# Values of a batch: a transpose of its q in place of a second product with x, in an attention and expert kernel

## The chip, the cores and the metric

One core of a Trainium2 chip. The metric is the time of one execution on the device in microseconds (us); three runs of the kernel before gave 274.42, 275.49 and 275.49, median 275.49.

## The reference

For each of 16 batches x is a 128 x 256 matrix (D features, T tokens). Keys, queries and values are the same projection q of x, in eight heads of 16 features; a 0/1 mask acts on the keys and on the rows. The attention's result is routed to one of eight experts and added to x.

```python
xt = jnp.transpose(x, (0, 2, 1))
q = xt @ Wq.T
qh = q.reshape(B, T, NH, dk).transpose(0, 2, 1, 3)
scores = scale * jnp.einsum('bhqd,bhkd->bhqk', qh, qh)
logits = (scores * cmask + (1.0 - cmask) * NEG) * rmask
attn = jax.nn.softmax(logits, axis=-1)
ctx = jnp.einsum('bhqk,bhkd->bhqd', attn, qh)
...
out = ctx @ Wo.T
...
logits = jnp.einsum('th,eh->te', x, router_w)     # x: the attention's result
top_vals, top_idx = jax.lax.top_k(logits, TOP_K)
...
act = jax.nn.silu(gate) * up                      # of the best expert
out_e = jnp.einsum('eti,ehi->eth', act, down_w)
```

## The kernel before

The program has one hand-written instruction list per engine. Everything is float32 except the scores: the masked q (`qm`) is split into three bfloat16 parts, and six products of parts, stacked along the contraction (`stack`, 96 rows for the maxima, 99 with the mask and the negated maximum), give float32 scores.

Work is a pipeline over 20 steps s, each with eight heads h. In step s TensorE (PE) does, head by head, the scores of batch s for its row maxima (`scores_for_max`, L504), the scores of batch s-2 for the exponential (`scores_for_exp`, L516), the products of batch s-2 and s-3 with the values (`apply_probs`, L528), and single pieces in between: at h = 2 the turning of the maxima of batch s-1 (`turn_max`, L493) and the projection of batch s+3 (`project_q`, L474); at h = 3 the turning of batch s-3's products (`turn_products`, L539); at h = 4 **the values of batch s** (`project_v`, L482); at h = 5 the context of batch s-3 (`turn_context`, L550); at h = 7 its output projection (L558).

VectorE (DVE) reduces each head's scores to maxima (`reduce_max`, L808), with two PSUM banks in turn, copies the turned maxima (L815), finds the best expert (L833 to L844, from step 4) and normalizes batch s-3 (`normalize`, L822 and L824, at h = 4). ScalarE (ACT) does the exponentials (L687) and most copies out of PSUM: q (`copy_q`, L672, at h = 2), values (`copy_v`, L680, at h = 5), products (L694), context and hidden rows. GpSimd (POOL) makes the parts of batch s+3 (`make_parts`, L266 to L277) and, before them in a step, splits the maxima of batch s-1 (`split_max`, L285, L287). SP's queue loads x (L365) and the mask rows for POOL (`load_cond`, L372), issues 8 of the 12 copies of parts into a stack (L377, `stack_parts`), the mask rows of a stack (L408) and further loads; ACT's queue issues the other 4.

q and values are two products with the same weights in two layouts: `project_q` holds the weights and streams x, so q stands with features on partitions; `project_v` holds x and streams the weights `wv_sb`, so values stand with tokens on partitions. Both read `x_sb`, a ring of NX = 6 batches whose slots are free when the values are made. `q_sb` has two slots. PE's list, per head:

```python
if h == 2:
    if there(s - 1):
        turn_max(s - 1)
    if there(s + 3):
        project_q(s + 3)
if h == 3 and there(s - 3):
    turn_products(s - 3)
if h == 4 and there(s):
    project_v(s)
```

Before the steps a start of its own runs: PE projects batches 0, 1 and 2; DVE masks batch 0 out of PSUM itself (L788, signalled by `first_masked`), splits it (L790 to L796, `first_hi`, `first_parts`), fills the constant rows of all stacks (L783) and makes the masks (L801, L802); ACT copies q of batch 1, issues its six parts of stack 0 (`stack_first`), copies q of batch 2 and issues its four parts of stack 1. After the steps come a routing part and 23 tiles of the experts with gathered rows (L594 to L646), which the change doesn't touch.

## Time and profile before

| | us |
|---|---|
| median of three runs (lowest, highest) | 275.49 (274.42, 275.49) |
| the profiled execution, its own time | 276.2 |
| its span | 274.4 |
| mean granted clock of TensorE, share of full speed | 0.954 |
| busy: PE, its weight loads, DVE, ACT, POOL | 231.6, 133.9, 145.5, 134.1, 116.3 |
| attention, steps 0 to 19 | 12.4 to about 176 |
| routing and experts | about 177 to 274 |

The span is what the profile shows between the first and the last instruction; the profiled execution's own time lies 1.8 us above it. Busy times overlap, and a busy PE isn't PE at its peak, since matmuls are pipelined and their ends modelled. The chain of waits goes back from the last instruction, at each step to what released it, or to the instruction ahead of it on its engine.

### The profile page before, as it was taken

The page shows a single profiled execution, that of the slowest core. Times are in us where ns is not written, and L with a number is a line of the kernel's source. Part 1 is how long each engine was busy: PE and PEld are TensorE (multiplying, and loading weights), DVE is VectorE, ACT ScalarE, POOL GpSimd, SP SyncE. Part 2 cuts the span into 40 slices and gives each one's busy share as a digit, 9 for nine tenths or more (in the row PEclk, how much of TensorE's full clock was granted, in tenths as well). Part 3 has the DMA queues.
Part 4 walks back from the last instruction along what each step waited for, and adds up shares of the span by engine and source line. Part 5 has one row for each costly group of instructions (what it writes and reads, how often), then busy time and mean ns, then how long its engine had stood idle before and what let it go on. Part 6 is the DMA issues. An engine that isn't in the chain of part 4 may idle for free.

```text
span 274.4 us, 5235 instructions
## 1 busy us (share of the span) xinstructions
PE 231.6 (84%) x1607; PEld 133.9 (49%) x1607; DVE 145.5 (53%) x366; ACT 134.1 (49%) x318; POOL 116.3 (42%) x213
## 2 busy tenths in 40 slices
PE   3379999999999999999999999411899999798980
PEld 1144645664665565556655644201555555455540
DVE  3887666776777777677767722390132222122230
ACT  1111466777677777667776788400332333232310
POOL 4776436633542443254101000156256666636441
PEclk9999999999999999999999999955899999989996
DMA  6655557557656665766557110004424444414210
GB/s 171 166 150 127 133 138 191 139 153 195 198 133 196 196 176 141 210 179 159 141 154 203 35 53 30 20 20 114 122 74 120 109 119 135 115 58 129 84 36 0
DMA packets 45067, 34.45 MB, mean 126 GB/s; under 512 B 5916, under 2 KB 43055, under 8 KB 45040
## 3 DMA queue, kind: packets, MB, share of 16 engines
q1 hardware_dynamic: 31408, 20.74, 27.9%
q0 software_dynamic: 2944, 8.24, 10.5%
q10 hardware_dynamic: 10688, 5.13, 7.3%
q8 instruction: 14, 0.23, 0.3%
q14 instruction: 13, 0.11, 0.1%
HBM read 16.97 MB, written 7.28 MB: 88 GB/s over the span
## 4 chain that ended last, share of the span: by engine, by line
PE 58%; DVE 14%; DMA 10%; issue 8%; POOL 6%; ACT 2%; ACTq 0%; POOLq 0%; DVEq 0%
PE bank L504 11%; PE bank L528 11%; DMA got<-rows_dram,take_i 9%; PE bank L516 8%; PE bank L626 6%; DVE row_max L808 6%; PE bank L550 4%; PE bank L558 4%; PE bank L474 3%; POOL out L352 3%; PE bank L646 2%; DVE ctx_sb L824 2%; PE bank L482 2%; PE bank L617 2%; PE bank L644 2%
## 5 line engine op out<-in xcount | busy, mean ns | idle before, releaser
L808 DVE TENSOR_REDUCE row_max<-bank 128x2 f32<-128x512 f32 x128 | 87.7, 690 | 36.9 <-PE bank L504 36.6
L687 ACT ACTIVATE probs<-bank 128x512 f32<-128x512 f32 x128 | 76.1, 598 | 35.8 <-PE bank L516 33.3
L504 PE MATMUL bank<-stack 96*128 96x256 bf16 x256 | 53.5, 298 | 6.6 <-DMA stack<-parts 3.7
L516 PE MATMUL bank<-stack 99*128 99x256 bf16 x256 | 50.2, 278 | 0.2
L528 PE MATMUL bank<-probs,v_sb 128*32 128x256 f32 x512 | 40.7, 391 | 0.2 <-ACT probs L687 0.2
L504 PEld LDWEIGHTS bank<-stack 96*128 96x128 bf16 x256 | 22.4, 104 | 34.1 <-issue 18.3
L352 POOL DMA_INDIRECT out<-y_sb,put_i x23 | 23.2, 1008 | 29.9 <-DVE y_sb L954 24.0
L946 DVE SCALAR_TENSOR_TENSOR act_sb<-silu,got,bank 128x176 f32<-128x176 f32 x23 | 9.2, 398 | 48.4 <-ACT silu L768 48.4
L626 PE MATMUL bank<-gu_sb,gotT 128*128 x92 | 33.7, 491 | 0.0
L266 POOL TENSOR_TENSOR qm<-q_sb,cond_all 128x256 f32<-128x256 f32 x15 | 10.9, 725 | 47.3 <-ACT q_sb L672 47.3
L516 PEld LDWEIGHTS bank<-stack 99*128 99x128 bf16 x256 | 24.5, 99 | 7.3 <-issue 2.5
L762 ACT COPY gotT<-bank 128x256 f32<-128x256 f32 x23 | 8.6, 373 | 38.3 <-PE bank L617 38.3
L356 POOL DMA_INDIRECT got<-rows_dram,take_i x23 | 22.5, 980 | 9.2 <-issue 6.7
L617 PE MATMUL bank<-ident,got 128*128 128x128 f32 x46 | 10.5, 313 | 11.2 <-DMA got<-rows_dram,take_i 11.1
L626 PEld LDWEIGHTS bank<-gu_sb,gotT 128*128 128x128 f32 x92 | 16.3, 198 | 5.8 <-issue 1.1
L474 PE MATMUL bank<-x_sb,wq_sb 128*128 128x256 f32 x32 | 14.1, 530 | 5.2 <-DMA wq_sb<-in_wqT 3.5
L768 ACT ACTIVATE silu<-bank 128x176 f32<-128x176 f32 x23 | 7.3, 318 | 22.5 <-PE bank L626 22.5
L954 DVE TENSOR_TENSOR y_sb<-bank,got 128x256 f32<-128x256 f32 x23 | 9.8, 425 | 13.8 <-PE bank L646 13.8
L528 PEld LDWEIGHTS bank<-probs,v_sb 128*32 128x32 f32 x512 | 10.2, 108 | 13.9 <-issue 9.9
L646 PE MATMUL bank<-dn_sb,actT 48*128 x46 | 16.2, 433 | 0.0
L672 ACT COPY q_sb<-bank 128x256 f32<-128x256 f32 x15 | 5.6, 373 | 20.1 <-issue 10.1
L294 POOL TENSOR_TENSOR earlier<-earlier,onehot 128x8 bf16<-128x8 bf16 x16 | 3.2, 198 | 27.3 <-DVE onehot L844 27.3
(111 smaller groups left out, 295.4 us busy)
## 6 DMA issues: line engine op xcount, KB each, us to landing
stack<-parts SPq DMA_DIRECT2D x126, 64.0 KB, 2.2
stack<-parts ACTq DMA_DIRECT2D x66, 64.0 KB, 2.1
gu_sb<-in_guT SPq DMA_DIRECT2D x8, 352.0 KB, 3.9
rows_dram<-h_sb SPq DMA_DIRECT2D x16, 132.5 KB, 2.1
x_sb<-in_x SPq DMA_DIRECT2D x16, 128.0 KB, 3.7
rows_dram<-in_x SPq DMA_DIRECT2D x16, 128.0 KB, 3.0
cond_all<-in_cond SPq DMA_DIRECT2D x12, 128.0 KB, 3.8
dn_sb<-in_dnT SPq DMA_DIRECT2D x4, 256.0 KB, 3.7
```

The costliest lines, as they stand in the source:

```text
L352: g.indirect_dma_start(out_rows, bass.IndirectOffsetOnAxis(ap=put_i[:, m:m + 1], axis=0), y_sb[c][:, :], None, bounds_check=TOK - 1, oob_i ...
L356: g.indirect_dma_start(got[c][:, :], None, rows_dram[:, :], bass.IndirectOffsetOnAxis(ap=take_i[:, n:n + 1], axis=0)).then_inc(got_in[c], 16)
L474: t_.matmul(bank[Q][:, 0:T], wq_sb[:, :], x_sb[:, b % NX, :], start=True, stop=True).then_inc(q_done, 1)
L504: mm = t_.matmul(bank[h % 2][:, q * T:(q + 1) * T], stack[k][0:ROWS, 0, h, q * P:(q + 1) * P], stack[k][0:ROWS, 1, h, :], start=True, stop ...
L516: mm = t_.matmul(bank[2 + h % 2][:, q * T:(q + 1) * T], stack[k][0:ROWS2, 0, h, q * P:(q + 1) * P], stack[k][0:ROWS2, 1, h, :], start=True ...
L528: mm = t_.matmul(bank[PV][c * VC:(c + 1) * VC, g * T:(g + 1) * T], v_sb[:, b % NV, k, HG * g + c, :], probs[:, HG * g + c, k, :], start=(k ...
L550: mm = t_.matmul(bank[POST][:, k * P:k * P + CX], ctx_sb[:, k, :], turn_rt[:, k, :], start=(k == 0), stop=(k == NT - 1), skip_group_check= ...
L617: mm = t_.transpose(bank[0][:, k * P:(k + 1) * P], got[c][:, at:at + P], ident[:, :])
L626: mm = t_.matmul(bank[1 + m2][:, 0:I2], gotT[:, m2, k, :], gu_sb[:, k, bass.ds(e, 1), :].rearrange("p a i -> p (a i)"), start=(k == 0), st ...
L646: t_.matmul(bank[4 + m2][:, 0:T], actT[0:IR, m2, 1, :], dn2_sb[:, bass.ds(e, 1), :].rearrange("p a t -> p (a t)"), start=False, stop=True) ...
L687: a.activation(probs[:, h, :, :].rearrange("p k t -> p (k t)"), bank[2 + h % 2][:, 0:NT * T], ACT.Exp, scale=float(DK) ** -0.5).then_inc(e ...
L808: v.tensor_reduce(row_max[:, b % 2, :, h:h + 1], bank[h % 2][:, 0:NT * T].rearrange("p (q k) -> p q k", q=NT), AX.X, ALU.max).then_inc(max ...
```

## The change

`project_v` and its weights go. In its place `turn_values(b)`, at the same h = 4, turns the 128 x 256 q of batch b, which is in SBUF, with two transposes against the identity, into the same PSUM columns. Since q orders its features head-minor (c h) and not head-major as the values did, `copy_v` reads PSUM in the order `(k c h)`. q now has to stay from its projection (step b-3) to its turning (step b): `q_sb` gets NQ = 6 slots, `x_sb` goes from six to four, and its slots are free when q is projected. Batch 0's q, which only DVE read out of PSUM before, must now be in SBUF too: ACT's list gets `copy_q(0)` ahead of `copy_q(1)`, with a wait for `first_masked`, and `project_q(1)` waits for that copy where it waited for `first_masked`.

```diff
 NV = 3
-NX = 6
+NX = 4
+NQ = 6
 NCOND = 4
-def adaln_ffn(nc, x, cond, wqT, wvT, woT, routerT, guT, dnT, out):
+def adaln_ffn(nc, x, cond, wqT, woT, routerT, guT, dnT, out):
     B, D, T = x.shape
...
         x_sb = sb("x_sb", [P, NX, T])
-        q_sb = sb("q_sb", [P, 2, T])
+        q_sb = sb("q_sb", [P, NQ, T])
         qm = sb("qm", [P, 2, T])
...
                 k, r = b % 2, b % NPARTS
-                pool.wait_ge(q_copied, b)
+                pool.wait_ge(q_copied, b + 1)
                 pool.wait_ge(cond_all_in[b % NCOND], 16 * (b // NCOND + 1))
                     pool.wait_ge(first_parts, 2)
-                g.tensor_tensor(qm[:, k, :], q_sb[:, k, :], cond_all[:, b % NCOND, :], ALU.mult).then_inc(qm_made, 1)
+                g.tensor_tensor(qm[:, k, :], q_sb[:, b % NQ, :], cond_all[:, b % NCOND, :], ALU.mult).then_inc(qm_made, 1)
                 pool.wait_ge(qm_made, b)
...
             if b >= NX:
-                eng.wait_ge(v_done, b - NX + 1)
+                eng.wait_ge(q_done, b - NX + 1)
             eng.dma_start(x_sb[:, b % NX, :], x[b]).then_inc(x_in[b % NX], 16)
...
                     pe.wait_ge(wq_in, 16)
-                elif b == 1:
-                    pe.wait_ge(first_masked, 1)
                 else:
-                    pe.wait_ge(q_copied, b - 1)
+                    pe.wait_ge(q_copied, b)
                 t_.matmul(bank[Q][:, 0:T], wq_sb[:, :], x_sb[:, b % NX, :], start=True, stop=True).then_inc(q_done, 1)
-            def project_v(b):
+            def turn_values(b):
+
+                pe.wait_ge(q_copied, b + 1)
                 if b == 0:
-                    pe.wait_ge(wv_in, 16)
+                    pe.wait_ge(consts_made, 2)
                 else:
                 for k in range(NT):
-                    mm = t_.matmul(bank[VM][:, T + k * P:T + (k + 1) * P], x_sb[:, b % NX, k * P:(k + 1) * P], wv_sb[:, :],
-                                   start=True, stop=True)
+                    mm = t_.transpose(bank[VM][:, T + k * P:T + (k + 1) * P], q_sb[:, b % NQ, k * P:(k + 1) * P],
+                                      ident[:, :])
                 mm.then_inc(v_done, 1)
...
                     if h == 4 and there(s):
-                        project_v(s)
+                        turn_values(s)
                     if h in (5, 6) and there(s - 2):
...
                 act.wait_ge(q_done, b + 1)
-                if b >= 3:
-                    act.wait_ge(qm_made, b - 2)
-                a.copy(q_sb[:, b % 2, :], bank[Q][:, 0:T]).then_inc(q_copied, 1)
+                if b == 0:
+                    act.wait_ge(first_masked, 1)
+                if b > NQ:
+                    act.wait_ge(qm_made, b - NQ)
+                if b >= NQ:
+                    act.wait_ge(v_done, b - NQ + 1)
+                a.copy(q_sb[:, b % NQ, :], bank[Q][:, 0:T]).then_inc(q_copied, 1)
             def copy_v(b):
...
                 a.copy(v_sb[:, b % NV, :, :, 0:DK],
-                       bank[VM][:, T:2 * T].rearrange("p (k h c) -> p k h c", k=NT, h=NH)).then_inc(v_copied, 1)
+                       bank[VM][:, T:2 * T].rearrange("p (k c h) -> p k h c", k=NT, h=NH)).then_inc(v_copied, 1)
             def exponential(b, h):
...
             load_cond(act, 2)
-            act.dma_start(wv_sb[:, :], wvT).then_inc(wv_in, 16)
             load_cond(act, 3)
             act.dma_start(cond_sb[:, :], cond).then_inc(cond_in, 16)
+            copy_q(0)
             copy_q(1)
...
     data = {
-        "x": x, "cond": cond_2048, "wqT": wqT, "wvT": np.asarray(L0_cond_Wq).T, "woT": L0_cond_Wo.T, "routerT": L0_ffn_router_w.T,
+        "x": x, "cond": cond_2048, "wqT": wqT, "woT": L0_cond_Wo.T, "routerT": L0_ffn_router_w.T,
         "guT": np.concatenate([L0_ffn_gate_w.transpose(0, 2, 1), L0_ffn_up_w.transpose(0, 2, 1)], axis=2),
```

On ACT, at the start, the kernel before has

```order
L721 DMA wv_sb<-in_wvT 128x128
L372 DMA cond_all<-in_cond 128x256
L723 DMA cond_sb<-in_cond 16x256
L672 ACT_TABLE_LOAD
L672 COPY q_sb<-bank 128x256 [waits q_done]
L377 DMA stack<-parts 16x8x256 [waits first_hi]
```

and the changed one

```order
L371 DMA cond_all<-in_cond 128x256 x4
L725 DMA cond_sb<-in_cond 16x256
L675 ACT_TABLE_LOAD [waits first_masked]
L675 COPY q_sb<-bank 128x256 [waits q_done] x2
L376 DMA stack<-parts 16x8x256 [waits first_hi]
```

There are two copies of q (batches 0 and 1) where there was one (batch 1), one load less, and the table load has a wait ahead of it.

On PE, at the start, before (L474 projects q, L504 is scores, `first_masked` DVE's first operation):

```order
L474 MATMUL bank<-x_sb,wq_sb 128x256 [waits wq_in,x_in0]
L474 MATMUL bank<-x_sb,wq_sb 128x256 [waits first_masked,x_in1]
L474 MATMUL bank<-x_sb,wq_sb 128x256 [waits q_copied,x_in2]
L504 MATMUL bank<-stack 128x256 [waits stack_in0]
L504 MATMUL bank<-stack 128x256 x3
```

and now:

```order
L471 MATMUL bank<-x_sb,wq_sb 128x256 [waits wq_in,x_in0]
L471 MATMUL bank<-x_sb,wq_sb 128x256 [waits q_copied,x_in1]
L471 MATMUL bank<-x_sb,wq_sb 128x256 [waits q_copied,x_in2]
L503 MATMUL bank<-stack 128x256 [waits stack_in0]
L503 MATMUL bank<-stack 128x256 x3
```

Nothing has moved; the second projection waits for ACT's copy in place of DVE's product.

On PE in step 1, from the scores of h = 4 to those of h = 5, before:

```order
L504 MATMUL bank<-stack 128x256 [waits max_done]
L504 MATMUL bank<-stack 128x256
L482 MATMUL bank<-wv_sb,x_sb 128x128 [waits max_copied]
L482 MATMUL bank<-wv_sb,x_sb 128x128
L504 MATMUL bank<-stack 128x256 [waits max_done]
L504 MATMUL bank<-stack 128x256
```

and now:

```order
L503 MATMUL bank<-stack 128x256 [waits max_done]
L503 MATMUL bank<-stack 128x256
L481 MATMUL bank<-ident,q_sb 128x128 [waits max_copied,q_copied]
L481 MATMUL bank<-ident,q_sb 128x128
L503 MATMUL bank<-stack 128x256 [waits max_done]
L503 MATMUL bank<-stack 128x256
```

The place and the count of issued matmuls are the same; a transpose is issued as a matmul against the identity.

## Rows read from the trace of the kernel before

**Rows 1.** The page: busy time by engine, and the chain that ended last by engine.

```profile
PE 231.6 (84%) x1607; PEld 133.9 (49%) x1607; DVE 145.5 (53%) x366; ACT 134.1 (49%) x318; POOL 116.3 (42%) x213
...
PE 58%; DVE 14%; DMA 10%; issue 8%; POOL 6%; ACT 2%; ACTq 0%; POOLq 0%; DVEq 0%
```

**Rows 2.** The chain of waits, 80 to 110 us: start us, us, what.

```profile
88.06 0.69 DVE row_max L808
...
97.58 0.69 DVE row_max L808
...
99.81 0.44 DVE ctx_sb L824
```

**Rows 3.** Timeline, 97 to 101.5 us: start us, us, engine, line, operation, count [idle before].

```profile
98.48 0.61 PE L482 MATMUL bank<-wv_sb,x_sb 128*128 128x128 f32 x4
...
100.29 0.73 PE L550 MATMUL bank<-turn_rt,ctx_sb 128*128 128x136 f32 x4 [0.20 <-DVE ctx_sb L824]
...
101.50 0.60 ACT L687 ACTIVATE probs<-bank 128x512 f32<-128x512 f32 x1 [1.07 <-PE bank L516]
```

**Rows 4.** Timeline, step 13.

```profile
136.98 0.42 DVE L824 TENSOR_TENSOR ctx_sb<-bank,rsum 128x256 f32<-128x256 f32 x1
...
137.49 0.73 PE L550 MATMUL bank<-turn_rt,ctx_sb 128*128 128x136 f32 x4
```

**Rows 5.** The chain of waits, steps 2 and 3.

```profile
33.28 0.85 PE bank L482 x4
...
34.14 0.22 PE bank L504 x2
...
41.07 0.44 PE bank L539 x4
...
41.95 0.45 PE bank L482 x4
```

**Rows 6.** Instructions of L482 and L539: duration ns min/median/max, first and last start.

```profile
L482 PE MATMUL bank<-wv_sb,x_sb x64: 273/275/422, 17.4 to 153.5; 128*128 128x128 f32 x64
...
L539 PE MATMUL bank<-ident,pv_sb x64: 270/272/330, 40.9 to 173.4; 128*128 128x128 f32 x64
```

**Rows 7.** Timeline, the first 15 us.

```profile
4.12 1.28 ACT L672 ACT_TABLE_LOAD   x1 [4.12 <-issue]
...
5.80 1.19 PE L474 MATMUL bank<-x_sb,wq_sb 128*128 128x256 f32 x2 [1.10 <-DVE qm L788]
...
7.03 0.37 ACT L672 COPY q_sb<-bank 128x256 f32<-128x256 f32 x1 [1.62 <-PE bank L474]
...
10.19 0.67 POOL L277 TENSOR_TENSOR parts<-rest,parts 128x256 bf16<-128x256 f32 x1
...
12.43 1.03 PE L504 MATMUL bank<-stack 96*128 96x256 bf16 x4 [3.69 <-DMA stack<-parts]
...
13.21 1.41 DVE L802 CAST mask<-cond_sb 16x2048 bf16<-16x2048 f32 x1
...
13.62 1.52 POOL L273 TENSOR_TENSOR rest<-qm,parts 128x256 f32<-128x256 f32 x1
```

**Rows 8.** Timeline, PE in steps 1 and 2.

```profile
22.25 0.10 PEld L493 LDWEIGHTS bank<-ident_b,max_parts 128*16 128x16 bf16 x2 [0.41 <-POOL max_parts L287]
...
27.77 0.64 PE L516 MATMUL bank<-stack 99*128 99x256 bf16 x2
...
30.36 1.22 PE L474 MATMUL bank<-x_sb,wq_sb 128*128 128x256 f32 x2
```

**Rows 9.** Timeline of SP's queue, then DMA issues (KB each, us to landing).

```profile
18.63 5.33 SPq L377 DMA_DIRECT2D stack<-parts  x8
...
24.08 2.00 SPq L408 DMA_DIRECT2D stack<-mask  x3
...
x_sb<-in_x SPq DMA_DIRECT2D x16, 128.0 KB, 3.7
...
stack<-mask SPq DMA_DIRECT2D x16, 8.0 KB, 2.0
```

More of the change, by code:

```diff
@@ L90, in adaln_ffn @@
         wq_sb = sb("wq_sb", [P, P])
-        wv_sb = sb("wv_sb", [P, P])
         wo_sb = sb("wo_sb", [P, P])
@@ L166, in adaln_ffn @@
         wq_in = sem("wq_in")
-        wv_in = sem("wv_in")
         wo_in = sem("wo_in")
```

## Prediction

> **What bounds the kernel now.** I read the page first [rows 1]: PE is busy for 84% of the span and holds 58% of the chain that ended last, DVE 14%. That invites "two of four PE passes fewer in each batch is a gain". A share is an average over stages, so I went on to the chain of waits in order of time, stage by stage. The attention part has three regimes (h counts the heads; step s scores batch s for its maxima, turns the values of batch s at h = 4, exponentiates batch s-2, normalizes batch s-3).
>
> *Steps 4 to 12.* From the scores of h = 3 on, the chain leaves PE for DVE: a maximum, the routing operations, a maximum, the reciprocal and the normalization L824, and only then goes back to PE with L550; there are nine such passages, 9.5 us apart (88.06, 97.58), and one, from 97.58 to 99.81 + 0.44 = 100.25, stands in [rows 2]. The product under change, L482, lies inside it, at 98.48, and PE then waits for ctx_sb at L550 [rows 3]. *Steps 13 to 15* (no L474 any more): the chain runs through L482, but ctx_sb is finished at 136.98 + 0.42 = 137.40, just before L550 begins at 137.49 [rows 4]. *The ramp, steps 0 to 3*: L482 is on the chain in each, three times with 0.85 us (the third at 33.28) and then at 41.95 with 0.45 [rows 5]. Between these two PE's pace doubles: the lower level of its clock (1.2 GHz) up to about 33.9, the upper (2.4 GHz) from there.
>
> **Fewer passes.** L482 left 64 records for 32 issued matmuls, two passes each; L539, a transpose of the same type and shape, left 64 for 64 issued [rows 6]. So a batch goes from four passes to two, at 0.11 us a pass (0.45 and 0.44 for four in [rows 5]): 0.22 us less, 3.5 us of PE work over 16 batches. By regime:
> - Steps 4 to 12: 0. DVE covers it; PE's wait before L550, 0.20 now, grows to some 0.4. Were that cover gone, it would be worth 9 x 0.22 = 2.0.
> - Steps 13 to 15: the DVE chain is next in line after 137.49 - 137.40 = 0.09, less the 0.04 that a handover takes (100.25 to 100.29 in [rows 2, 3]): 0.05 each, 0.15 in all; bounds 0 and 0.66.
> - Step 3: 0.22; no routing work is ahead of its ctx_sb yet.
> - Steps 0, 1, 2: half of 0.85, 0.43 each, 1.28 in all, if nothing else holds PE up.
>
> By itself that would be 1.65 us. Here I weigh a rule. The transposes of L539 take 272 ns in the median, and four of them cover 0.44 at 41.07, where L482's passes cover as much at the upper pace; nothing slows around them [rows 5, 6]. The Trainium skill ("TensorE: Matmul & The Clock Gate", Part 4) says that the full clock doesn't engage for transposes; this trace, where they stand amid matmuls, doesn't show that, so I keep 0.22. What the rule would do is a rival below.
>
> **The copy out of PSUM** (L680) now reads with a step of eight elements. No row of ACT reads so; a gain is bounded by nothing on the chain (0), and ACT waits 1.07 us before the next exponential behind it [rows 3], so up to a microsecond more costs 0 too. Taken at 0. The dropped load of wv_sb frees an issue slot on ACT before 4.1, with nothing behind it to profit: 0. The x ring of four waits for a projection three steps back, the q ring for values turned three steps back: 0.
>
> **The start.** Here something is added. The copy of batch 0's q is put ahead of batch 1's on ACT, with a wait for DVE's first_masked, and in the order of the changed kernel that wait stands ahead of the table load. Before, the table load ran at 4.12, in idle time, for 1.28 [rows 7]. Now it begins only when L788 has ended, at about 5.7 (the 5.80 of PE's second L474 waited for the same), and ends at 7.0; the copy of batch 0 ends at 7.4. PE, which now waits for it, starts batch 1's L474 at 7.54 in place of 5.80; batch 1's copy follows 1.23 later, as before: 8.77 in place of 7.03. **A shift of 1.74 us.** Queued behind it:
> - ACT's six stack loads of batch 0. The first scores, 12.43, move to 14.17. But DVE works on the masks (L802) until 13.21 + 1.41 = 14.62 [rows 7], and the first maximum moves from about 14.6 to 14.85 only: 0.3.
> - POOL's parts of batch 1, finished 10.86 (L277, 10.19 + 0.67), would come at 12.6. But a POOL operation beside DVE's mask work is stretched: L273 takes 1.52, from 13.62 on, where its like takes 0.67 [rows 7]. The last operation of batch 1 now meets this, and I put its end at 13.8, a little after L802's start at 13.21: 2.95 late.
> - SP's queue. It issues eight parts of batch 1, four small loads, eight parts of batch 2 (18.63 to 23.96) and the masks from 24.08 without a pause [rows 9], and inherits 2.95. The first mask is issued at 27.0 and, 2.0 later, has landed at 29.0. PE wants it for the first L516, at 27.77 [rows 8].
> - Parts of batch 2, again stretched by L802, come 1.2 late; ACT's copy of batch 3 stands behind two of their loads, POOL's parts of batch 3 behind that copy, and the split of the maxima and L493 (22.25, [rows 8]) behind those: about 23.5. Less 0.43 for step 1 that is 0.8 late at L516, under the mask's 1.3. What steps 0 and 1 gained is lost in these waits.
>
> So at the first L516 the program is 29.05 - 27.77 = 1.3 us late. Bounds: 0.8 (POOL isn't stretched, SP inherits 1.74 only) and 2.4 (x of batch 5, issued at 29.0, lands 3.7 later [rows 9], at 32.7, and L474 of step 2, wanted at 30.36 + 1.3 = 31.7, waits for it). I take 1.3: the masks' own row carries it, and x was wanted 4.2 after its issue (26.1 to 30.36), which even the slow landing met.
>
> **Sum** against the profiled execution, 276.2 (span 274.4 and 1.8 around it): +1.3 for the start, -0.43 for step 2, -0.22 for step 3, 0 for nine steps, -0.15 for the last three: +0.5, 276.7. This assumes that the clock rises at the same place in PE's work. The median of the runs is 275.49, 0.7 under this execution, so on their scale the forecast is 276.0.
>
> **Rivals.**
> *Slower: the clock rises later still.* Before its pace doubled, PE worked nearly without a gap from the first L516 at 27.77 on. Now it has two new holes of about a microsecond, ahead of 23.5 and of 29. If the rise slips 2 to 4 us past 33.9 + 1.3 = 35.2, each microsecond of PE work at the lower pace loses half: +1 to +2 on top, 277 to 278, say 277.5. It decides once the rise is later than 37. Against: from 29.05 on PE is as full as before, and the rise may also come at 33.9 as before, which gives back 0.4 (275.6). A late x of batch 5 (+1.1, 277.1) ends in the same region.
> *Faster: the start is swallowed.* If table load, POOL and SP catch up before 27.8, all 1.65 stay: 275.5 - 1.65 = 273.8. For it: the masks give the first scores 1.4 of cover. Against: SP has no pause in which to catch up [rows 9].
> *Faster: warm steps gain after all*, 0.22 in nine steps: 276.0 - 2.0 = 274.0. Against: PE waits for ctx_sb there already [rows 3].
> *The clock falls at the turned values.* Of the 9.5 us of a step PE carries all but the passage, 9.5 - 2.7 = 6.8; at the lower pace one step alone costs as much again, so 282 or more. By the skill's Part 4 this would be the likely case. L539's rows speak against it.
> *The change doesn't halve the passes.* Then 0.8 isn't gained: 276.8.
>
> **Chances.** Forecast 0.46 (own range 275.3 to 276.9); later clock or late x 0.27; start swallowed 0.12; warm gain 0.08; clock falls 0.03; passes not halved 0.04. The range, 274.2 to 278.0, leaves out the clock's fall, most of the swallowed start and the far end of the late clock, some 0.18. A difference within 0.5% (1.38 us) is no change here. Faster by more: about half of the two faster cases, 0.12. Slower: most of the late clock, the fall, the tail of the forecast, 0.29. Same: the rest, 0.59.
>
> **What would show it.** Right: the table load at 5.7; L474's second start at 7.5; first scores at 14.2; POOL's last part of batch 1 done at 13.8; L493's first at 23 to 24; the first L516 near 29; 32 records of the turned values in place of 64; steps between 50 and 130 still 9.5 long; PE's wait before L550 up by 0.2. Wrong: a step of 9.4 or less, a first L516 before 28, or a table load that still runs at 4.

## The result, and the profile after

The changed kernel takes 276.08 us (median of 20 runs, 274.40 to 279.48); the kernel before, over 20 runs, 274.03 (272.05 to 275.49). Ratio 1.0079, interval 1.005 to 1.0108: **slower by 2.2 us**, 1.4 to 3.0 (this ratio leaves out one slow execution of the changed kernel). The forecast of 276.0 lies on the measured time through two errors that cancel: it started from 275.49, the median of the three runs then shown and also the highest of all 20, and added 0.5, where 2.2 was lost.

The page after, busy time and the chain that ended last, as in [rows 1]:

```profile
PE 226.6 (82%) x1575; PEld 128.3 (47%) x1575; DVE 145.7 (53%) x366; ACT 133.3 (49%) x319; POOL 116.4 (42%) x213
...
PE 48%; DVE 12%; DMA 12%; POOL 10%; issue 9%; SPq 4%; ACT 3%; ACTq 1%; POOLq 0%; DVEq 0%
```

PE is busy 5.0 us less and carries ten points less of the chain; POOL and SP's queue carry 8 more. The work left PE, and other things took its place in the chain, most of them in the start and the steps just after it. The turned values and their copy out of PSUM, one line each (duration ns min/median/max):

```profile
L481 PE MATMUL bank<-ident,q_sb x32: 270/273/421, 17.7 to 155.1; 128*128 128x128 f32 x32
...
L683 ACT COPY v_sb<-bank x16: 363/365/372, 19.7 to 156.3; 128x256 f32<-128x256 f32 x16
```

32 records in place of 64, 273 ns where [rows 6] have 275 for the product and 272 for a transpose. The strided copy costs nothing: 365 ns in the median, 366 before.

**The start.** Timeline of the changed kernel, answering to [rows 7]:

```profile
5.62 1.28 ACT L675 ACT_TABLE_LOAD   x1 [5.62 <-DVE qm L791]
...
7.43 1.19 PE L471 MATMUL bank<-x_sb,wq_sb 128*128 128x256 f32 x2 [2.76 <-ACT q_sb L675]
...
8.66 0.37 ACT L675 COPY q_sb<-bank 128x256 f32<-128x256 f32 x1 [1.38 <-PE bank L471]
...
11.62 1.22 DVE L804 TENSOR_SCALAR mask<-cond_sb 16x2048 bf16<-16x2048 f32 x1
11.82 1.54 POOL L276 TENSOR_TENSOR parts<-rest,parts 128x256 bf16<-128x256 f32 x1
...
14.15 1.03 PE L503 MATMUL bank<-stack 96*128 96x256 bf16 x4 [3.79 <-DMA stack<-parts]
```

The table load stands behind DVE's L791, batch 1's copy is 1.63 us later than in [rows 7], and POOL's last part of batch 1, beside the mask work, takes 1.54 us where it took 0.67. It ends at 13.36 (10.86 before). SP's queue takes the delay on to the first L515, the first scores for the exponential (in [rows 8, 9]: L493 22.25, mask 24.08, L516 27.77):

```profile
23.27 0.38 PE L492 MATMUL bank<-ident_b,max_parts 128*16 128x128 bf16 x2 [1.41 <-POOL max_parts L286]
...
27.22 1.84 SPq L407 DMA_DIRECT2D stack<-mask  x3
...
28.63 0.61 PE L503 MATMUL bank<-stack 96*128 96x256 bf16 x2 [0.62 <-DMA stack<-parts]
...
29.19 0.58 PE L515 MATMUL bank<-stack 99*128 99x256 bf16 x2
```

The last wait ahead of L515 is that of L503, 0.62 us for the last stacked part of batch 2, which landed at 28.59. The mask, which the prediction named, landed at 29.06 and would by itself have allowed 29.1. Both come from SP's queue.

**Where the 1.3 us of the start grew.** Timeline of PE after, from the sixth head of step 2 on, then the same six instructions of the kernel before (L503 was L504 there, L527 L528, L471 L474):

```profile
34.87 0.63 PE L503 MATMUL bank<-stack 96*128 96x256 bf16 x2
...
35.86 0.90 PE L527 MATMUL bank<-probs,v_sb 128*32 128x256 f32 x8
...
36.70 0.39 PE L503 MATMUL bank<-stack 96*128 96x256 bf16 x2
...
38.88 0.39 PE L503 MATMUL bank<-stack 96*128 96x256 bf16 x2 [0.45 <-DMA stack<-parts]
...
39.42 0.64 PE L527 MATMUL bank<-probs,v_sb 128*32 128x256 f32 x8
...
41.85 0.70 PE L471 MATMUL bank<-x_sb,wq_sb 128*128 128x256 f32 x2
```

```profile
33.93 0.43 PE L504 MATMUL bank<-stack 96*128 96x256 bf16 x2
...
34.51 0.64 PE L528 MATMUL bank<-probs,v_sb 128*32 128x256 f32 x8
...
35.08 0.39 PE L504 MATMUL bank<-stack 96*128 96x256 bf16 x2
...
36.64 0.38 PE L504 MATMUL bank<-stack 96*128 96x256 bf16 x2
...
37.49 0.64 PE L528 MATMUL bank<-probs,v_sb 128*32 128x256 f32 x8 [0.25 <-ACT probs L687]
...
39.93 0.70 PE L474 MATMUL bank<-x_sb,wq_sb 128*128 128x256 f32 x2
```

The first pair is 0.94 us late: 1.42 at the first L515, less 0.43 for step 2 and 0.05 in smaller waits. Then the pace (0.63 us for two products of 256 columns at the lower clock, 1.2 GHz, and 0.38 at the upper, 2.4) doubles: in the first row of the kernel before, at about 34.0, and inside L527 after, at 36.4. By the next head the distance is 1.62, so the later rise cost 0.68. Two heads on PE waits for the last stacked part of batch 3, which is late itself. The chain of waits names it:

```profile
34.05 0.60 SPq L376
34.65 0.04 issue
34.69 4.14 DMA stack<-parts
```

4.14 us from issue to landing, where the median is 2.3. The distance is 2.24 at this head and 1.93 at its products, L527, for which the kernel before had waited 0.25 for ACT; it is 1.92 at the projection (last rows). Less step 3's 0.22, the writing of step 4's context begins 1.71 late, at 54.02 (52.31 before).

The two amounts, 0.68 and 0.31, don't stand side by side: had the clock risen earlier, PE would only have waited longer for the same landing at 38.83. Two experiments below have, up to this point, the same instructions as the changed kernel (4 and 8; they differ from step 5 on), and show how much of this is one execution's draw. First the head at which the changed kernel waited 0.45, in experiment 8, then the products behind it in experiment 4:

```profile
39.37 0.39 PE L503 MATMUL bank<-stack 96*128 96x256 bf16 x2 [1.20 <-DMA stack<-parts]
```

```profile
38.70 0.64 PE L527 MATMUL bank<-probs,v_sb 128*32 128x256 f32 x8 [0.25 <-ACT probs L690]
```

In experiment 8 the clock rose at 35.6, 0.8 earlier than in the changed kernel's profile, the last part landed at 39.32, and step 4's context is 2.20 late. In experiment 4 the rise came at 36.3, the part landed at 37.62, before PE wanted it, and the context is 1.00 late. So one start gives a lateness of 1.00, 1.71 or 2.20 there, and a difference between two single profiles below about 1.2 us shows nothing by itself. The slow landing has a place, though: SP issued this part at 34.07 to 34.93 in the three, and it took 3.6 to 4.4 us; the kernel before issued it at 31.94 and had it 1.99 later, while its own transfers issued at 33.2 and 33.3 took 4.0 and 3.5. The delayed queue pushes the part into a stretch in which transfers are slow. What slows them isn't shown.

The clock has a history too. The changed kernel was at the upper pace once before, from 19.4 on (a row of 0.39), and fell back at 22.8, while PE waited 1.41 for the maxima:

```profile
19.62 0.39 PE L503 MATMUL bank<-stack 96*128 96x256 bf16 x2 [0.19 <-DVE row_max L811]
```

```profile
34.00:36.00 2.00, 2.00 (x14) 0.50 0.46 114
36.00:38.00 2.00, 2.00 (x22) 0.89 0.28 69
```

(Two windows of PE: busy time, then the granted clock, whose mean of 0.89 puts the change at 36.4.) The profile of the kernel before has no such early stay, nor has experiment 8's; experiment 4's has one, from 19.2 to 22.6.

**The warm steps.** DVE's and PE's rows of steps 11 to 13, against [rows 3, 4]:

```profile
120.67 0.42 DVE L827 TENSOR_TENSOR ctx_sb<-bank,rsum 128x256 f32<-128x256 f32 x1
130.16 0.42 DVE L827 TENSOR_TENSOR ctx_sb<-bank,rsum 128x256 f32<-128x256 f32 x1
130.64 0.73 PE L549 MATMUL bank<-turn_rt,ctx_sb 128*128 128x136 f32 x4 [0.42 <-DVE ctx_sb L827]
139.31 0.73 PE L549 MATMUL bank<-turn_rt,ctx_sb 128*128 128x136 f32 x4
```

9.50 us a step as before, and PE's wait before L549 is 0.42 in place of 0.20. One of the steps took 9.65 (82.52 to 92.17), so step 12's context is 1.87 late (130.16 against 128.29); at step 15 L549 (156.50, 154.72 before) is 1.78 late. The two profiled executions end only 0.3 us apart (spans 274.4 and 274.7), because from step 15's context to the end the one (before) took 120.2 us and the other 118.7. The edit hardly touches that part, and it takes 117.1 to 121.9 in the profiled executions below: two spans compared here give its scatter. I compare the contexts, with the 1.2 us above in mind, and medians of many executions.

### The profile page after: what moved, and what is told of

Same layout as the page of the kernel before. It is cut to its first block, busy times and chain, and to the rows that moved or that the text cites. A ratio compares the mean times of both kernels' runs of the same rounds, so it can differ in the third digit from the quotient of the medians.

```text
span 274.7 us, 5185 instructions
## 1 busy us (share of the span) xinstructions
PE 226.6 (82%) x1575; PEld 128.3 (47%) x1575; DVE 145.7 (53%) x366; ACT 133.3 (49%) x319; POOL 116.4 (42%) x213
## 4 chain that ended last, share of the span: by engine, by line
PE 48%; DVE 12%; DMA 12%; POOL 10%; issue 9%; SPq 4%; ACT 3%; ACTq 1%; POOLq 0%; DVEq 0%
PE bank L527 10%; DMA got<-rows_dram,take_i 9%; PE bank L503 8%; PE bank L515 6%; PE bank L625 5%; DVE row_max L811 5%; PE bank L549 4%; PE bank L557 4%; POOL out L351 3%; SPq L376 3%; PE bank L471 3%; PE bank L645 2%; DVE ctx_sb L827 2%; PE bank L616 2%; DMA stack<-parts 2%
## 5 line engine op out<-in xcount | busy, mean ns | idle before, releaser
L690 ACT ACTIVATE probs<-bank 128x512 f32<-128x512 f32 x128 | 76.1, 596 | 37.6 <-PE bank L515 35.6
L503 PE MATMUL bank<-stack 96*128 96x256 bf16 x256 | 53.1, 294 | 6.3 <-DMA stack<-parts 4.9
L515 PE MATMUL bank<-stack 99*128 99x256 bf16 x256 | 50.4, 279 | 0.2
L527 PE MATMUL bank<-probs,v_sb 128*32 128x256 f32 x512 | 41.0, 393 | 0.0
L503 PEld LDWEIGHTS bank<-stack 96*128 96x128 bf16 x256 | 21.6, 102 | 34.8 <-issue 17.3
L351 POOL DMA_INDIRECT out<-y_sb,put_i x23 | 23.2, 1007 | 28.5 <-DVE y_sb L957 22.3
L625 PE MATMUL bank<-gu_sb,gotT 128*128 x92 | 33.0, 482 | 0.0
L265 POOL TENSOR_TENSOR qm<-q_sb,cond_all 128x256 f32<-128x256 f32 x15 | 11.9, 790 | 48.9 <-ACT q_sb L675 48.9
L515 PEld LDWEIGHTS bank<-stack 99*128 99x128 bf16 x256 | 24.5, 100 | 7.7 <-issue 2.9
L471 PE MATMUL bank<-x_sb,wq_sb 128*128 128x256 f32 x32 | 14.1, 529 | 6.8 <-DMA wq_sb<-in_wqT 3.5
L527 PEld LDWEIGHTS bank<-probs,v_sb 128*32 128x32 f32 x512 | 10.2, 108 | 13.8 <-issue 13.1
L549 PE MATMUL bank<-turn_rt,ctx_sb 128*128 128x136 f32 x64 | 11.7, 305 | 5.2 <-DVE ctx_sb L827 4.8
L675 ACT COPY q_sb<-bank 128x256 f32<-128x256 f32 x16 | 6.0, 373 | 19.2 <-PE bank L471 9.6
```

The costliest lines, as they stand in the source:

```text
L351: g.indirect_dma_start(out_rows, bass.IndirectOffsetOnAxis(ap=put_i[:, m:m + 1], axis=0), y_sb[c][:, :], None, bounds_check=TOK - 1, oob_i ...
L471: t_.matmul(bank[Q][:, 0:T], wq_sb[:, :], x_sb[:, b % NX, :], start=True, stop=True).then_inc(q_done, 1)
L503: mm = t_.matmul(bank[h % 2][:, q * T:(q + 1) * T], stack[k][0:ROWS, 0, h, q * P:(q + 1) * P], stack[k][0:ROWS, 1, h, :], start=True, stop ...
L515: mm = t_.matmul(bank[2 + h % 2][:, q * T:(q + 1) * T], stack[k][0:ROWS2, 0, h, q * P:(q + 1) * P], stack[k][0:ROWS2, 1, h, :], start=True ...
L527: mm = t_.matmul(bank[PV][c * VC:(c + 1) * VC, g * T:(g + 1) * T], v_sb[:, b % NV, k, HG * g + c, :], probs[:, HG * g + c, k, :], start=(k ...
L549: mm = t_.matmul(bank[POST][:, k * P:k * P + CX], ctx_sb[:, k, :], turn_rt[:, k, :], start=(k == 0), stop=(k == NT - 1), skip_group_check= ...
```

## The experiments

Ratios are to the kernel before, run on the same chip at the same time, which had medians of 274.32, 275.14, 274.78 and 275.16 in the four sets (1 to 4; 5 to 8; 9 to 11; 12). "ctx" is the time at which the writing of step 4's normalized context begins, in one profiled execution: 52.31 before, 54.02 after. The times at which the clock rises are those at which the listed granted clock changes, and the durations of PE's products agree with them.

**1. The table load freed.** Theory: the start carries the loss. Batch 0's copy waits for `first_masked` alone (which implies q); with one wait in place of two, the table load stands ahead of it.

```diff
-                act.wait_ge(q_done, b + 1)
                 if b == 0:
                     act.wait_ge(first_masked, 1)
+                else:
+                    act.wait_ge(q_done, b + 1)
```

> The start's theory (the late copy of batch 1's q costs the time): with batch 0's copy waiting for first_masked alone, the wait goes with the copy and the table load runs in idle time near 3.6. Batch 1's copy then starts at 7.3 (8.66 in the change, 7.03 before), POOL's parts of batch 1 end near 11.1, before DVE's mask work, and the first exponential's scores come near 27.8 (29.19 in the change, 27.77 before). The turned values then give 0.43 + 0.22 + 0.1 behind it: 0.9 us under before, some 2.6 under the change: ratio 0.997. Rival (the turning itself, or its new waits on PE, cost the time in the later steps): the change's 1.008 stays, less at most 0.3 us.

Measured: 273.63, ratio 1.0003 (0.9966 to 1.0039). Its timeline:

```profile
3.65 1.28 ACT L676 ACT_TABLE_LOAD   x1 [3.65 <-issue]
...
7.33 0.37 ACT L676 COPY q_sb<-bank 128x256 f32<-128x256 f32 x1 [1.37 <-PE bank L471]
...
10.50 0.67 POOL L276 TENSOR_TENSOR parts<-rest,parts 128x256 bf16<-128x256 f32 x1
...
27.78 0.63 PE L515 MATMUL bank<-stack 99*128 99x256 bf16 x2
```

The load runs in idle time again, POOL is past its parts before the masks (0.67 us again), the first L515 is where it was before the change, the pace rises at about 34.1, ctx is 51.91. The ratio's interval lies below the whole of the change's (1.005 to 1.0108): the loss is the start's.

**2. The start alone**, on the kernel before: batch 0's copy first with its two waits, PE's and POOL's waits as in the change, values still a product.

```diff
-                elif b == 1:
-                    pe.wait_ge(first_masked, 1)
                 else:
-                    pe.wait_ge(q_copied, b - 1)
+                    pe.wait_ge(q_copied, b)
...
                 act.wait_ge(q_done, b + 1)
+                if b == 0:
+                    act.wait_ge(first_masked, 1)
...
+            copy_q(0)
             copy_q(1)
```

> The kernel before with nothing of the change but its start: batch 0's q is copied too (nobody reads it), the wait for first_masked ahead of the table load, and the second projection waits for that copy. The values stay a product with the weights. The start's theory: batch 1's copy at 8.66, first exponential's scores at 29.2, and none of the 0.43, 0.22 and 0.1 come back: about 0.75 us slower than the change, 2.8 over before, ratio 1.010. Rival (the turned values cost time): not over 1.004, the rest of the change's 1.008 being the turning's.

Measured: 275.91, ratio 1.0072 (1.0042 to 1.0102), some 2.0 us, about as much as the whole change.

```profile
5.84 1.28 ACT L672 ACT_TABLE_LOAD   x1 [5.84 <-DVE qm L789]
...
29.09 0.63 PE L514 MATMUL bank<-stack 99*128 99x256 bf16 x2
```

The first L514 is 1.32 late, the pace rises at about 36.3 (after an early stay, 19.2 to 22.6) though PE holds no transposed values at all, and ctx is 54.04.

**3. An own PSUM bank for batch 0's q**, so that neither its copy nor PE's next projection is in the way (its copy stands behind batch 2's). PE's second projection still waits for `first_masked`.

```diff
-                t_.matmul(bank[Q][:, 0:T], wq_sb[:, :], x_sb[:, b % NX, :], start=True, stop=True).then_inc(q_done, 1)
+                t_.matmul(bank[Q if b else POST][:, 0:T], wq_sb[:, :], x_sb[:, b % NX, :], start=True, stop=True).then_inc(q_done, 1)
...
-            copy_q(0)
             copy_q(1)
             stack_first(act, 1)
             copy_q(2)
+            copy_q(0)
```

> The values turned as in the change, with the start of before: batch 0's q is projected into a PSUM bank of its own (free until step 3), so that its copy can come after batch 2's; the second projection waits for first_masked as before. The start's theory: batch 1's copy at 7.03 again, first exponential's scores no later than 27.4 (one of the halved products lies between them and L493), then 0.43, 0.22 and 0.1 less: 1.2 us under before, ratio 0.9955. Rival (the turning costs time): at or above 1.000. Steps from 50 on stay 9.5 us long by both; only if warm steps gained would they be 9.3.

Measured: 273.88, ratio 1.0004 (0.997 to 1.0038). The first L517 comes at 27.23, 0.54 ahead of the kernel before, and step 2's sixth head (32.95) 0.98 ahead; but the pace, after an early stay from 18.9 to 22.4, rose only at about 36.0, and ctx is 52.42, 0.11 behind. In this profile everything that start and passes had given went into a clock that rose 2.0 us later. The executions of this kernel fall into two groups by their mean granted clock: five at 0.919 to 0.930 (this profile's is 0.930), with a median of 274.3 us, and seven at 0.951 to 0.961, with 273.5. That a late rise behind an early stay is what sets them apart is likely, not shown: there is a trace of only one of them.

**4. The transposes of steps 5 to 11 issued twice**, on the changed kernel: the freed passes put back where I had costed them at 0.

```diff
-                for k in range(NT):
+                for k in list(range(NT)) * (2 if 5 <= b <= 11 else 1):
                     mm = t_.transpose(bank[VM][:, T + k * P:T + (k + 1) * P], q_sb[:, b % NQ, k * P:(k + 1) * P],
```

> The change with the two transposes issued twice in steps 5 to 11: 0.22 us more of PE work in each of seven steps that DVE is said to cover. The cover theory: PE's wait for ctx_sb shrinks from 0.4 to 0.2 and the steps stay 9.5: 0.0 us against the change, 1.008 against before. Rival (PE is the bound of these steps): 7 x 0.22 = 1.5 us over the change, 1.014, steps 9.7 long.

Measured: 274.79, ratio 1.0033 (1.0002 to 1.0065). The steps stay 9.50 long (one 9.65, as in the changed kernel). It lies 1.1 us below experiment 2 on the same chip, which has its start but not the transposes in the ramp; this is the best price that I have for the halved passes there. Experiment 1, in the same set, is 1.2 us faster than it. Its own interval overlaps the change's, which was measured in another set of runs: with the same start and more work it lost 0.9 us, not 2.2, so the size of the loss is less sure than its sign.

**5. The own bank, and no wait on the second projection.** Edit 3 without `pe.wait_ge(first_masked, 1)` for b == 1 (the bank it protected is no longer shared).

> As e3_own_bank_waits, but the second projection waits for nothing (its bank is free): batch 1's copy at 5.9 in place of 6.97, POOL's parts of batch 1 a microsecond earlier, those of batch 2 partly before DVE's mask work. The start's theory: L493's first at 21.3 to 22 (22.12 in e3), attention 0.2 to 0.8 us shorter than in e3, ratio to before 0.997. If the clock's rise decides instead (it came at 36.3 in e3 and at 34.0 in the kernel before, although e3 was 1.0 us ahead by then), a start earlier by that much moves the end of attention only as far as the rise moves, and the ratio stays at 1.000.

Measured: 274.02, ratio 0.9974 (0.9945 to 1.0003).

```profile
6.02 0.37 ACT L673 COPY q_sb<-bank 128x256 f32<-128x256 f32 x1 [1.10 <-PE bank L471]
...
26.66 0.63 PE L515 MATMUL bank<-stack 99*128 99x256 bf16 x2
...
33.82 0.39 PE L503 MATMUL bank<-stack 96*128 96x256 bf16 x2
```

The first L515 is 1.11 earlier than before the change, the pace is up by 33.1, and ctx is 50.83, 1.48 ahead. The change, its start repaired, is as fast as the kernel before or a little faster.

**6. SP's queue relieved**, on the changed kernel: the weights of the output projection and of the router, 1.5 to 1.9 us of SP's queue, are issued from ACT's, ahead of its work.

```diff
-            sp.dma_start(wo_sb[:, :], woT).then_inc(wo_in, 16)
+            act.dma_start(wo_sb[:, :], woT).then_inc(wo_in, 16)
```

(and the two router loads in the same way.)

> The change, with the three loads that SP issues between the stacks of batches 1 and 2 (output weights and two router pieces, 1.9 us of SP's queue) moved to ACT's queue, into its idle time before 5.6. If SP's queue carries part of the lateness (mask of stack 0 before the first exponential's scores at 29.19, stack of batch 3 before step 3 at 38.88, where PE waited 0.45), the first exponential's scores come at 28.4 to 28.5, where POOL's chain holds them, and the wait before step 3 goes: 0.8 to 1.2 us under the change, ratio to before near 1.004. If POOL's chain or the clock alone carries it: the change's 1.008 within 0.2 us.

Measured: 275.29, ratio 1.0015 (0.9983 to 1.0047). First L511 (the first scores for the exponential) 28.56, the wait of 0.45 on batch 3's parts is gone, the pace rises at about 34.8, ctx 52.65. Of the 1.71, 1.37 come back in the profile, but not all of it is the queue's: experiment 4, with the queue as in the change, had its first L515 at 28.60 and no wait either. What the queue did carry is in its own times: the first mask is issued at 25.25, where the three profiles of the unrelieved start have 26.57 to 27.42, and the last part of batch 3 at 32.92, ahead of the slow stretch, and lands at 34.95.

**7. Edits 5 and 6 together.**

> e5_own_bank_free with the three loads of e6 on ACT's queue. SP isn't late in e5, so this tells whether SP's queue matters without the delayed start: start's theory says no, within 0.3 us of e5, ratio near 0.997. If the mask or a stack still holds PE: 0.5 us or more under e5.

Measured: 273.55, ratio 0.9970 (0.9936 to 1.0003), ctx 51.37: no more than edit 5. The three loads, ahead of the table load on ACT, push it to 5.39, and batch 1's parts on POOL end 0.6 us later than in experiment 5. What SP won the start may have lost; the profiled execution is 3.5 us above the median, so its ctx says little.

**8. Four times in steps 5 to 11**, one execution (277.51 us):

> The change with the two transposes issued four times in steps 5 to 11: 0.66 us more PE work in each. The cover is 0.4 us by the trace of the change, so by the cover theory each of these steps grows by 0.66 - 0.4 = 0.2 to 0.3 and reads 9.7 to 9.8 us, where one issue more (e4_turn_twice) left 9.5. If PE were the bound: 9.5 + 0.66 = 10.2.

The chain of waits in one such step, and L481's own row:

```profile
62.61 0.22 PE bank L515 x2
62.83 0.88 PE bank L481 x8
63.71 0.22 PE bank L503 x2
```

```profile
L481 PE MATMUL bank<-ident,q_sb x74: 270/273/422, 17.8 to 156.6; 128*128 128x128 f32 x74
```

Seven steps took 67.64 us (64.00 to 131.64), 9.66 each (single steps 9.51 to 9.81), and the chain now stays on PE nearly throughout. Six passes more are 0.66, the step grew by 0.16: in the changed kernel PE has 0.50 to spare in a step, in the kernel before it had 0.28. The difference, 0.22, is what the change earned there, and nothing behind it uses it. The median of 74 transposes stays at 273 ns at a granted clock of 1.00. The rule of the Trainium skill that was weighed above ("TensorE: Matmul & The Clock Gate", Part 4: no full clock for transposes) isn't borne out by these rows, in which transposes stand amid products.

**9 to 11. The pace itself.** If the time of the rise decides so much, take it away: TensorE gets products that nobody reads (in a bank that isn't in use yet) where it idles in the start and in steps 0 and 1. Three kernels: edit 5 with them (9), the kernel before with them (10), the changed kernel with them (11).

```diff
+            def fill(n):
+                for i in range(n):
+                    t_.matmul(bank[3][:, 0:P], ident_b[:, :], ident_b[:, :], start=True, stop=True)
...
+            pe.wait_ge(consts_made, 3)
+            fill(32)
...
                         scores_for_max(s, h)
+                        if s < 2:
+                            fill(28 if (s, h) == (0, 1) else 2)
```

> The kernel with batch 0's own bank and a free second projection, with products that nobody reads added on TensorE: 32 of 128 columns in bf16 between the first projections and the first scores, 28 while VectorE makes the masks, and 2 behind each pair of scores of steps 0 and 1. Theory A (what the first steps lack is TensorE's full pace: in that kernel a pair of 256-column products took 0.63 us from 23 to 33 us and 0.38 after): the pace stays at 0.38 through the stretch of 22 to 33 us, batch 4's context is written 1.5 to 3 us earlier than its 50.83, and the ratio to the kernel before is 0.987 to 0.992. Theory B (in those steps the chain is held by VectorE's reductions, the maxima's way over DMA and ScalarE's exponentials, whatever TensorE's pace): under 0.5 us gained, ratio about 0.997. If the added products themselves stand in the way (they run at half pace: 0.11 us each), it is slower, by up to 3 us.

> The kernel before with the same added products, at the same places. Theory A (pace): its pace rose at about 34.0; with a rise before 22 us batch 4's context, 52.31 without them, comes 1.5 to 3 us earlier, ratio 0.989 to 0.995. Theory B (other engines hold these steps): 51.8 to 52.3, ratio 0.998 to 1.000.

> The changed kernel with the same added products. If the time at which the pace rises (36.1 here, 34.0 in the kernel before) is what makes the change lose more than the 1.3 us of its start, then with the pace high in both the change stands 0.9 to 1.3 us behind the filled kernel before, by the start alone, with nothing given back by the halved passes (they were worth 0.11 us each at half pace, half that at full pace and nothing where VectorE covers them). If the loss has nothing to do with the pace, the distance stays at the 1.9 us of before and after.

Measured: (9) 272.39, ratio 0.9930 (0.9895 to 0.9965); (10) 272.12, ratio 0.9932 (0.9903 to 0.9961); (11) 275.39, ratio 1.0056 (1.0019 to 1.0094). In (10) ctx is 49.96, 2.35 earlier than without the products: theory A holds, in its size too. In (9) it is 50.48, only 0.35 before experiment 5's, for there the pace fell again (experiment 12); its ratio is still 0.4% below that of experiment 5, though the intervals overlap. Kernels 9 and 10 are equally fast: with the pace cared for, the change adds nothing that these runs can tell. Windows of 2 us of kernel 10 (busy PE, PEld, DVE, ACT, POOL, granted clock, DMA share, GB/s):

```profile
24.00:26.00 2.00, 2.00 (x13) 1.49 (x13) 1.22 (x3) 0.37 (x1) 1.76 (x4) 0.50 0.43 107
26.00:28.00 2.00, 1.93 (x14) 1.07 (x14) 1.94 (x4) 0.61 (x2) 1.79 (x7) 0.86 0.27 69
28.00:30.00 2.00, 1.92 (x14) 1.29 (x15) 1.46 (x4) 1.55 (x3) 0.02 (x1) 1.00 0.77 108
```

The clock fell at about 23.2, soon after PE had waited 1.40 us for the split maxima, and was back at 26.5, not at 34.0. But kernel 11 doesn't stand 0.9 to 1.3 us behind kernel 10, as I expected, nor 1.9: it is 3.3 behind, and against the changed kernel without the products it gained nothing that its ratio can tell (1.0056 against 1.0079, the intervals overlap). Its PE timeline says why:

```profile
21.51 0.61 PE L503 MATMUL bank<-stack 96*128 96x256 bf16 x2 [1.38 <-DMA stack<-parts]
...
37.21 0.39 PE L503 MATMUL bank<-stack 96*128 96x256 bf16 x2 [1.26 <-DMA stack<-parts]
```

Once TensorE works at full pace (here from 14.5 to 21.3 and from 28.1 on), the scores of steps 1 and 3 wait for stacked parts. Step 1 begins 2.62 us later than in kernel 10 (18.89), and 1.20 later than in the changed kernel without the products (20.31). Later SP's queue has no slack either: in the chain of waits from 45 to 100 us its issues hold most of the time, and one step is 10.22 long (71.38 to 81.60) with PE waiting 0.65 for x.

```profile
by line: SPq L376 57.4%; SPq L407 8.2%; SPq L426 8.2%; issue 7.4%; SPq L421 6.7%; SPq L364 5.3%; SPq L371 4.9%; SPq L418 3.4%; SPq L385 0.2%
```

```profile
78.41 0.70 PE L471 MATMUL bank<-x_sb,wq_sb 128*128 128x256 f32 x2 [0.65 <-DMA x_sb<-in_x]
```

(The expectation priced a halved pass at 0.11 us at half pace. That is the price at full pace, [rows 5]; at half pace it is 0.21.)

**12. Edit 9 with SP's queue relieved** in a better place: ACT issues the three loads at the end of step 0, when it has nothing else to do.

```diff
+                if s == 0:
+                    act.dma_start(wo_sb[:, :], woT).then_inc(wo_in, 16)
```

> The kernel with the own bank and the added products, with SyncE's three loads of the output's and the router's weights (1.89 us of its queue, from 15.14 on) issued by ScalarE at the end of step 0 instead. With the pace up, that kernel's next waits were all on what SyncE's queue brings: 0.45 us on the stacked parts of batch 2, 0.31 on the mask rows, 0.49 on x of batch 5. Theory A (the queue of SyncE is what holds steps 2 and 3 once TensorE has its pace): those three waits go, and with them the fall of the pace between 28 and 32 us that followed them; batch 4's context, about 50.1 there, comes 0.8 to 2.0 us earlier, ratio 0.986 to 0.991, better than both kernels that were compared. Theory B (the transfers themselves or ScalarE's queue, which now holds the three, are late in their place): no gain, ratio about 0.993.

Measured: 272.0, ratio 0.9878 (0.9833 to 0.9922), 3.4 us faster than the kernel before and the best of all. A window of kernel 9, then the same of kernel 12:

```profile
30.00:32.00 2.00, 2.00 (x11) 1.54 (x10) 1.31 (x2) 1.19 (x2) 1.46 (x3) 0.50 0.49 132
```

```profile
30.00:32.00 2.00, 2.00 (x23) 0.98 (x25) 1.59 (x4) 1.76 (x5) 1.85 (x4) 1.00 0.48 124
```

Kernel 9 waited 0.45 us for parts, 0.31 for a mask row and 0.49 for x between 25 and 28.4, and its clock fell behind that, from 28.6 to 32.0. In kernel 12 none of these waits is left, the clock is up from 21.0 on, and ctx is 48.35: 3.96 ahead of the kernel before, 3.90 still at step 12. The kernel before with both the products and the relieved queue was not run, so nothing of the 1.2% can be put down to the transposes.

## Why the prediction was right, and where it wasn't

- **Fewer passes in the warm steps, 0**: right. The steps are 9.50, PE's wait grew from 0.20 to 0.42, and experiments 4 and 8 put passes back without a cost until the slack of 0.50 was used up.
- **Steps 13 to 15, -0.15**: -0.09. The chain passed to DVE there, as said.
- **The copy out of PSUM, 0**: right, 365 ns against 366.
- **The start, +1.3**: +1.42. Table load 5.62 (5.7), second projection 7.43 (7.5), first scores 14.15 (14.2), POOL done 13.36 (13.8), L492 23.27 (23 to 24), mask 27.22 (27.0), first L515 29.19 (29.05). The links held but for the last: the wait that ended last ahead of L515 was for batch 2's parts, not for the mask, which was 0.1 under it. Experiments 1 and 2 confirm the cause, 1 by taking the table load's wait away and 2 by making the start alone. Experiments 4 and 8 had the first L515 at 28.60 and 29.41 with the same start.
- **Steps 2 and 3, -0.43 and -0.22**: they are in the rows. What is left of them in the time is less sure: 0.4 us in the profile of experiment 1 (no difference in its ratio), 1.1 between experiments 2 and 4.
- **The sum, +0.5, was too small**; the contexts say +1.78, the runs +2.2. Two steps of the prediction failed, and both lie behind the start. First, the sentence "this assumes that the clock rises at the same place in PE's work": that place was at 34.9 here (34.0 and the 0.94 by which PE was late; the 35.2 of the prediction left out step 2's 0.43), and the rise came at 36.4, for +0.68. Second, the sum had no term for batch 3's last part, which landed after 4.14 us at 38.83. That landing alone sets the distance of 1.93, 0.31 above what the rise had made, so that either error would have been enough for most of it. The rival "the clock rises later still" named the first mechanism, but asked 1 to 2 us of it and a rise past 37; the truth lay between the two cases. The rest is one step of 9.65 (+0.15), and 0.2 in the start and the last steps. By the same count experiment 4's profile is 1.00 late at step 4 and experiment 8's 2.20, where the prediction's terms give 0.65.
- **The scale**: 275.49 was 1.5 above the median of 20 runs, the other half of the coincidence: the number came out by luck, the links of the start didn't. The chances I gave (no change 0.59, slower 0.29) were the wrong way round for a ratio whose interval begins at 0.5%.

What stays open: what decides when the clock rises. The rise that lasted came at 33.8 to 35.6 in the five profiles that show no early stay at the upper level (before, 1, 6, 7, 8), and at 36.0 to 36.4 in four of the five that show one from about 19 to 22.7 (after, 2, 3, 4; experiment 5, which also had one, rose at 33.1). Experiment 2 rules out that the transposes do it, experiment 3 that the lateness of the start alone does. And since experiments 4 and 8 and the changed kernel run the same instructions up to there and differ in it, part of the 2.4 us between the two profiles compared above is chance and not the change's.

## What to carry to other kernels

When a change trades engine work for a dependence, ask where the dependence falls, above all in the start of the program: here 3.5 us less TensorE work bought nothing in steps that VectorE holds, and one copy with one wait more in the first 6 us cost 2. Where the lower clock level covers a ramp, find its rise in the rows first, in more than one profile of the same start, and price every shift with and without it, since the clock can add to a delay or hide one. Once it is up, look who is next: the filled idle time alone gave 0.7%, and with the relieved queue 1.2%.

## What the hardware showed unexpectedly

- The place of the table load depends on how many waits stand before ACT's first copy: with two (the changed kernel) it ran only after `first_masked`, at 5.62; with one (experiment 1), at 3.65, ahead of it. It takes 1.28 us either way.
- POOL's operations beside DVE's bf16 mask work took 1.46 to 1.70 us where they take 0.67 or 0.72 elsewhere, and a cast 1.27 in place of 0.40; one operation caught by it was a good part of the start's delay.
- The listed granted clock reads 1.00 ahead of its first change, whatever the level. For the kernel before that is all the time up to 34.0, in which the pace is the lower one (0.63 us for what takes 0.38), so its mean of 0.954 flatters it; from the first change on, list and durations agree (0.50 from 22.8 to 36.4 in the changed kernel). The durations are the safer reading.
- A 64 KB part of a stack takes 2.0 us from issue to landing at 31.94 and 3.6 to 4.4 from 34.07 on, in a stretch in which the kernel before too has transfers of 3.5 and 4.0.
- 128-column products that nobody reads made the kernel before 0.7% faster; what the rows show of them is the pace, up from 12.9 to 23.1 and from 26.5 on.
